# Column sums in four quarters of the array, maps placed and spread by DMA, and an iteration of 75 ticks instead of 83

## The chip, the cores and the metric

The kernel runs on one core of a Trainium2 chip. The metric is the device time of one execution in microseconds. Three executions of the kernel before took 13227.06 us in the median, 13216.12 at the least and 13255.0 at the most. The profile below is of one further execution.

## The reference, cut to what matters

An input of 32 images with 96 channels of 56 x 56 pixels goes through two blocks, all in float32.

```python
# block 0: an inverted bottleneck with 576 hidden channels
h = relu(bn(einsum('oc,bchw->bohw', w1, x)))       # 96 -> 576
h = relu(bn(dwconv3x3(h, wdw)))                    # depthwise
x = x + bn(einsum('oc,bchw->bohw', w2, h))         # 576 -> 96
# block 1
mag  = abs(rfft2(x)); fe = mag.mean(1)             # spectrum, its mean over channels
ca   = sigmoid(... pooled convolutions of mag ...) # one scale per channel
mean = x.mean(1);  l2 = sqrt((x*x).mean(1) + 1e-6)
s    = conv15x1, conv1x15 over [mean, l2, resize(fe)]
sa   = sigmoid(conv1x1(relu(conv3x3(s))))          # one map of 56 x 56
y    = x * ca * sa
freq = resize(abs(rfft2(y)).mean(1))
aux  = [y, 4 coordinate planes, freq]
offset, gate, y_base = conv3x3(aux)                # 18, 50 and 96 outputs
sampled = bilinear samples of y at 9 taps x 3136 places, by offset
z    = (1 - gate) * y_base + gate * einsum(sampled, def_w)
out  = relu(batchnorm(z, over all images) + x)
```

## The kernel before, in words

One iteration of a hand-written software pipeline works on four images at once. `new` and `old` go through block 0 ("expanding"), `at` goes through spectrum, attention, second spectrum and convolution ("attend"), and `sa` is sampled. Each engine runs the same list of **ticks** in order, and semaphores keep the engines together, so a tick has no fixed length. An iteration has `TICKS = N_TH + LAG_TURN` = 83 ticks. There are 35 iterations (`run`): i = -2 to 2 written out, a hardware loop with two iterations in its body, and the last four written out.

**Sampling.** An image has 75 parts of three taps and 128 places each (`N_TH`). GpSimd gathers a part with three indirect DMAs (L555) into one of six buffers of `gbuf`. VectorE interpolates part n at tick n+1 (`lerp`, L1238: three instructions on 192 columns, then three on 96). TensorE turns it at tick n+3 (L765), multiplies every third tick (`taps`, L773), VectorE mixes (L1246), TensorE turns the result (L778). Parts 0 to 74 of an image all lie in its own iteration, so ticks 76 to 82 have no interpolation.

**Expanding.** `expanding()` gives each tick its step of block 0. It starts for the next image at tick `START` = 73 and goes on to tick 72 of the following iteration. An image has 40 products "unit" on TensorE (L585 to L588), evacuated by ScalarE (L836, L848) through a single PSUM bank; 18 half-units of depthwise convolution with eight steps each on VectorE (L1106, 144 instructions of 784 columns), where ScalarE does the first tap (L861); and two sets of four products "project" (L599, ten matmul instructions each), which ScalarE evacuates (L825) and VectorE adds to x one tick later (L1116). `expand_schedule` spreads the 144 depthwise steps over two stretches of ages, in inverse proportion to VectorE's other work in each tick. No depthwise step lies between the stretches nor around the end, and there the products "project" stand: at ticks 22 to 25 and 68 to 71.

**Attention.** `attend_schedule` gives the ticks of `at` by hand: rows and columns of the first spectrum at ticks 0 to 10, channel sums, `energy0` at 15, `pooled` at 16 (L1135 and following on VectorE), the small maps to `spatial` at 21, `scale` at 22 to 27 (L1163), the second spectrum at 28 to 38 with the turned corners of y at 29 to 39 (L743, L963, L1175, L1178), `energy1` at 42, `resize1` at 43, the convolution at 45 to 67 (L753, 18 matmul instructions for each of 25 groups), and row numbers and weights at 69 to 72. VectorE does its part of each one tick later (`DVE_LAG`).

**Sums over channels before.** Means and mean squares take a product with a column of ones for each image row (L689): 112 matmul instructions for the means of an image and 112 for the squares, each with one output column. An energy takes 29 products that gather into one another's rows by a sliding one-hot matrix `pick` (L663, 58 instructions, twice per image). The map sa is spread over the 96 channels by 56 products with a broadcast column of the identity (L733, 112 instructions), and VectorE's `scale` reads it from PSUM.

SyncE issues all plain DMAs in the order of the ticks, and waits in that same order. After the pipeline a last pass reads z and x again, adds, and writes the output (from about 12848 us on).

Of the kernel before, what the change touches and what calls it, by code (L numbers as in the profile page):

```python
# [19 lines left out]
F32 = mybir.dt.float32  # L20
# [35 lines left out]
N_MEANS = 4  # L56
FFT_USES = 2 * 7 + 2 * 8
SMALL = ("means", "sums", "energy0", "resize", "along_w", "along_h", "squeeze", "conv3", "excite", "energy1", "resize1")
# [72 lines left out]
TICKS = N_TH + LAG_TURN  # L131
# [3 lines left out]
START = 73  # L135
MIDDLE = 31


def attend_schedule():
# [10 lines left out]
    put("means", N_MEANS, 0)  # L150
    put("sums", N_MEANS, 12)
    for tick, name in ((11, "squares"), (12, "root0"), (15, "energy0"), (16, "pooled"), (16, "resize"), (17, "along_w"), (18, "along_h"),
                       (19, "conv3"), (20, "squeeze"), (20, "logits"), (21, "excite"), (21, "spatial")):
        put(name, 1, tick)
# [14 lines left out]

def expanding(tick, new, old):  # L170
# [9 lines left out]
def expand_schedule():  # L180
# [4 lines left out]
    other = [1.8 if LAG_DVE <= t < N_TH + LAG_DVE else 0.2 for t in range(TICKS + DVE_LAG)]  # L185
    for t, name, _ in ATTEND:
        other[t + DVE_LAG] += {"rows_and_weights": 2.5, "corners": 0.4, "scale": 1.5, "cols0": 0.25, "cols1": 0.25, "pooled": 3.0}.get(name, 0)
# [51 lines left out]
BEFORE_SCALE = F_USE["rows1", "turn", 0]  # L239
assert all(name == "scale" or not uses(name, j) for st, name, j in ATTEND if 22 <= st < 28)  # L240


def build(nc, d, out):

    x1_d = nc.dram_tensor("x1_scratch", [N, C, PIX], F32, kind="Internal").ap()
    z_d = nc.dram_tensor("z_scratch", [N, C, FLAT], F32, kind="Internal").ap()
    freq_d = nc.dram_tensor("freq_scratch", [H, W], F32, kind="Internal").ap()
    corner_d = [nc.dram_tensor(f"corner_scratch{k}", [GRID, 4 * C], F32, kind="Internal").ap() for k in range(2)]

    with ExitStack() as ctx:  # L250
# [32 lines left out]
        smap = sb("smap", [W, 3, H])  # L283
# [31 lines left out]
        pick = sb("pick", [C, 2 * KW - 1])  # L315
# [28 lines left out]
        spec = abuf[0:C, :].rearrange("p (k h) -> p k h", h=H)  # L344
        hid = mag[:, 0:NT * GATC].rearrange("p (t c) -> p t c", c=GATC)
# [25 lines left out]
        s_pick = sem("s_pick")  # L371
# [22 lines left out]
        s_bc = sem("s_bc")  # L394
# [39 lines left out]
        def run(eng, iteration):  # L434

            def single(i):
                iteration(*(Img(None, k) if 0 <= k < N else None for k in (i + 2, i + 1, i, i - 1)))
# [3 lines left out]
            with eng.Fori(1, N // 2 - 2) as m:  # L441
                for p in range(2):
                    iteration(Img(m, 3 + p), Img(m, 2 + p), Img(m, 1 + p), Img(m, p))
            for i in range(N - 3, N + 1):
# [6 lines left out]
        def _(sp):  # L451
# [9 lines left out]
            def iteration(new, old, at, sa):  # L461
                for tick in range(TICKS):

                    t, rest = divmod(tick - LAG_TURN - 1, 3)
                    if sa is not None and rest == 0 and 0 <= t < NT and (t % 4 == 3 or t == NT - 1):
# [999 lines left out]
```

## Time and profile before

| what | us |
|---|---|
| time, median of 3 | 13227.06 |
| the profiled execution's own time | 13255.07 |
| its span (first to last instruction) | 13253.2 |
| VectorE (DVE) busy, share of the span | 79% |
| ScalarE (ACT) busy, share of the span | 39% |
| GpSimd (POOL) busy, share of the span | 60% |
| mean granted TensorE clock, 1 being the upper of its levels (2.4 GHz) | 0.783 |

An engine's busy time counts its own instructions without waits. PEld is TensorE's weight loads, which run beside its matmuls. One float32 matmul of the program appears as two matmul instructions. A row of a timeline merges neighbouring instructions of one line.

### The profile page before, as it was taken

To read this page: it belongs to the slowest core of one execution; us is meant where nothing else is said; L and a number is where in the kernel's file an instruction comes from. 1 tells how busy PE (TensorE), PEld (TensorE's weight loads), DVE (VectorE), ACT (ScalarE), POOL (GpSimd) and SP (SyncE) were. 2 spreads that over 40 slices of the span, in tenths; PEclk is the share of its full clock that TensorE was granted. 3 is DMA by queue.
4 is the path that set the end of the run, shared out by engine and by line. 5 is a ranking of instruction groups with operands and counts; after the bars stand their busy time and mean duration, and the time that the engine had idled before them with its cause. 6 is when DMAs were issued, how large, how long until landed. Compare 5 with 4: busy or idle time off the path is not lost.

```text
span 13253.2 us, 225759 instructions
## 1 busy us (share of the span) xinstructions
PE 11160.4 (84%) x72518; PEld 9166.9 (69%) x72518; DVE 10476.7 (79%) x23249; ACT 5229.4 (39%) x10057; POOL 7956.7 (60%) x7204
## 2 busy tenths in 40 slices
PE   4899888889888898988888898898888889889840
PEld 1677677777767777776777777677777767777730
DVE  6688888888888888888888888888888878887542
ACT  2434443434444343444444344434434443443212
POOL 0166666667666666666666666666666666667750
PEclk7788777878778777877878787777888777788755
DMA  0154444445444444444444444444454444444569
GB/s 19 41 154 135 137 136 121 143 137 153 132 137 136 127 142 140 143 140 136 134 132 141 144 142 135 138 128 134 140 151 141 135 138 129 136 138 149 161 182 288
DMA packets 625532, 1830.83 MB, mean 138 GB/s; under 512 B 134439, under 2 KB 244527, under 8 KB 608950
## 3 DMA queue, kind: packets, MB, share of 16 engines
q0 software_dynamic: 460800, 1416.04, 36.6%
q1 hardware_dynamic: 163516, 399.67, 9.6%
q8 instruction: 629, 10.31, 0.3%
q14 instruction: 587, 4.81, 0.1%
HBM read 1534.82 MB, written 280.37 MB: 137 GB/s over the span
## 4 chain that ended last, share of the span: by engine, by line
PE 56%; DVE 20%; issue 9%; ACT 6%; DMA 6%; POOL 3%; SPq 0%; DVEq 0%; ACTq 0%; POOLq 0%
PE bank L753 13%; PE bank L773 9%; DVE sums L1106 8%; PE bank L599 6%; PE bank L588 5%; PE bank L765 4%; DVE gbuf L1238 4%; PE bank L689 3%; PE bank L629 3%; POOL gbuf L555 3%; PE bank L663 3%; DMA xb<-x_scratch 2%; DMA corner_scratch<-cort 2%; PE bank L648 2%; DMA gbuf<-corner_scratch,rowi 2%
## 5 line engine op out<-in xcount | busy, mean ns | idle before, releaser
L555 POOL DMA_INDIRECT gbuf<-corner_scratch,rowi x7200 | 7956.5, 1105 | 4876.8 <-PE bank L765 2307.0
L1238 DVE SCALAR_TENSOR_TENSOR gbuf<-gbuf,wts 128x192 f32<-128x192 f32 (+1 forms) x14400 | 4417.7, 361 | 493.3 <-DMA gbuf<-corner_scratch,rowi 459.5
L1106 DVE SCALAR_TENSOR_TENSOR sums<-hbuf,wdw,sums 128x784 f32<-128x784 f32 x3072 | 3174.0, 1033 | 66.2 <-issue 34.4
L753 PE MATMUL bank<-wc,aux 102*128 102x164 f32 x14400 | 2188.5, 308 | 11.5 <-DMA aux<-freq_scratch 11.5
L753 PEld LDWEIGHTS bank<-wc,aux 102*128 102x128 f32 x14400 | 2105.0, 195 | 100.1 <-DMA aux<-freq_scratch 15.9
L773 PE MATMUL bank<-wd,samp 97*128 97x96 f32 x14400 | 2135.8, 314 | 19.9 <-ACT zc L996 19.8
L773 PEld LDWEIGHTS bank<-wd,samp 97*128 97x128 f32 x14400 | 2083.0, 231 | 39.8 <-ACT samp L985 32.5
L985 ACT ACTIVATE samp<-bank 96x384 f32<-96x384 f32 x2400 | 1162.5, 484 | 1894.1 <-PE bank L765 1881.9
L588 PE MATMUL bank<-xb,w1t 96*128 96x392 f32 (+1 forms) x2240 | 1399.1, 717 | 433.4 <-ACT hbuf L836 403.2
L765 PE MATMUL bank<-ident,gbuf 128*96 128x128 f32 x7200 | 1422.2, 313 | 168.8 <-ACT samp L985 106.2
L836 ACT ACTIVATE hbuf<-bank,scb 128x392 f32<-128x392 f32 (+1 forms) x1024 | 706.8, 690 | 1464.7 <-PE bank L588 994.0
L765 PEld LDWEIGHTS bank<-ident,gbuf 128*96 128x96 f32 x7200 | 896.2, 143 | 448.9 <-issue 318.4
L599 PE MATMUL bank<-dwo,w2t 128*96 128x392 f32 (+1 forms) x2560 | 1067.3, 560 | 125.7 <-ACT hbuf L836 83.9
L588 PEld LDWEIGHTS bank<-xb,w1t 96*128 96x128 f32 x2240 | 459.1, 255 | 734.9 <-ACT hbuf L836 695.0
L599 PEld LDWEIGHTS bank<-dwo,w2t 128*96 128x96 f32 (+1 forms) x2560 | 423.5, 181 | 721.2 <-issue 562.7
L1116 DVE TENSOR_TENSOR xb<-w2o,xb 96x392 f32<-96x392 f32 x256 | 143.7, 561 | 940.5 <-ACT w2o L825 940.5
L1106 DVE SCALAR_TENSOR_TENSOR sums<-hbuf,wdw,dwo 128x784 f32<-128x784 f32 x512 | 528.3, 1032 | 173.7 <-ACT dwo L861 167.1
L629 PE MATMUL bank<-dftw,turned 113*96 113x116 f32 (+1 forms) x3584 | 600.5, 328 | 53.9 <-ACT turned L881 38.0
L648 PE MATMUL bank<-dfth,turned 112*96 112x112 f32 x3712 | 510.5, 284 | 98.3 <-ACT cort L963 38.8
L629 PEld LDWEIGHTS bank<-dftw,turned 113*96 113x96 f32 (+1 forms) x3584 | 528.0, 216 | 89.0 <-ACT turned L881 53.9
L867 ACT ACTIVATE dwo<-dwo,scb 128x1568 f32<-128x1568 f32 (+1 forms) x320 | 499.2, 1560 | 228.0 <-DVE dwo L1106 227.8
L825 ACT ACTIVATE w2o<-bank,scb 96x392 f32<-96x392 f32 x256 | 172.3, 673 | 968.2 <-PE bank L599 968.2
(155 smaller groups left out, 12037.1 us busy)
## 6 DMA issues: line engine op xcount, KB each, us to landing
corner_scratch<-cort SPq DMA_DIRECT2D x416, 384.0 KB
gbuf<-corner_scratch,rowi POOLq DMA_INDIRECT x7200
gbuf<-z_scratch SPq DMA_DIRECT2D x32, 1200.0 KB, 12.9
xb<-in_x SPq DMA_DIRECT2D x32, 1176.0 KB
x_scratch<-xb SPq DMA_DIRECT2D x32, 1176.0 KB, 6.3
xb<-x_scratch SPq DMA_DIRECT2D x32, 1176.0 KB, 16.8
out<-dwo SPq DMA_DIRECT2D x32, 1176.0 KB, 8.4
z_scratch<-zc SPq DMA_DIRECT2D x192, 192.0 KB, 3.1
```

What stands on the lines that cost most here:

```text
L555: pool.indirect_dma_start(out=gbuf[:, k, 4 * a:4 * a + 4, :].rearrange("p a c -> p (a c)"), out_offset=None, in_=corner_d[sa.par], in_offs ...
L588: mm = pe.matmul(bank[:, 0:rows * W], w1, xb[:, ex.par, r * W:(r + rows) * W], start=True, stop=True)
L599: mm = pe.matmul(bank[0:C, 0:CH * W], lhs, rhs, start=(k == 0), stop=(k == KT - 1))
L629: mm = pe.matmul(bank[0:C, a * 2 * FQ1:(a + 1) * 2 * FQ1], turned[0:112 + f, j % 2, a, :], dftw57[:, :] if f else dftw[:, :], start=True, ...
L648: mm = pe.matmul(bank[0:C, a * 112:(a + 1) * 112], turned[0:112, g % 2, a, :], dfth[:, :], start=True, stop=True)
L753: mm = pe.matmul(bank[:, a * CO:(a + 1) * CO], aux[:, q:q + P], wc[:, tap, :], start=(tap == 0), stop=(tap == TAPS - 1))
L765: mm = pe.transpose(bank[0:C, a * P:(a + 1) * P], gbuf[:, k, 4 * a, :], ident[:, :])
L773: mm = pe.matmul(y_bank[:, 0:C], samp[:, k, tap, :], wd[:, tap, :], start=(tap == 0), stop=(tap == TAPS - 1))
L836: act.activation(hbuf[:, v % 2, r - HALF * s + 1:r - HALF * s + 1 + rows, 1:57], l0_bank[:, 0:rows * W].rearrange("p (r w) -> p r w", w=W) ...
L985: act.activation(samp[0:C, sa.slot(NT, t, 2), 3 * th:3 * th + 3, :].rearrange("p a q -> p (a q)"), s_bank[0:C, 0:3 * P], ACT.Copy).then_in ...
L1106: dve.scalar_tensor_tensor(out=ends if tap == TAPS1 - 1 else acc, in0=hb[:, top:top + QUART, dx:dx + W], scalar=wdw[:, k, tap + 1:tap + 2] ...
L1238: ins = dve.scalar_tensor_tensor(out=to, in0=step, scalar=wts[:, sa.par, t, THIRD * th + a, axis:axis + 1], in1=to, op0=ALU.mult, op1=ALU.add)
```

## The change

1. **Channel sums.** A new helper does four products with 32 columns of ones, each into its own quarter of the bank's partitions. Means, squares and energies all use it: four products of 392 columns for half an image (two halves for means, two for squares), four of 448 for an energy. ScalarE evacuates the bank, and SyncE issues four DMAs that put the four rows where the map needs them. The squares are written into the grid of `aux` instead of `abuf`.
2. **Spreading sa.** SyncE writes the map to DRAM, waits, and reads it back into 96 partitions of `abuf`. VectorE's `scale` waits for that and reads it from there; the 112 matmul instructions of L733 are gone.
3. **Order.** Maps are now row by row, so `along_h` comes ahead of `along_w`. `squares` moves from 11 to 10, means from 0 to 11, `energy0` from 15 to 13, `pooled` from 16 to 14.
4. **Ticks.** `TICKS` is 75, so the lags of sampling run over into the next iteration (`sampling`, with a fifth image `last`). Attention starts `AHEAD` = 8 ticks before the iteration (`attending`). `START` is 60, `MIDDLE` 28. There are 36 iterations. The other steps of attention keep their ticks in attention's own count, and so stand 8 ticks earlier in the iteration's.

```diff
-N_MEANS = 4
+N_MEANS = 2
-TICKS = N_TH + LAG_TURN
+TICKS = N_TH
-START = 73
-MIDDLE = 31
+AHEAD = 8
+START = 60
+MIDDLE = 28
...
+def attending(tick, at, old):
+    return (at, tick + AHEAD) if tick + AHEAD < TICKS else (old, tick + AHEAD - TICKS)
+def sampling(tick, lag, sa, last):
+    return (sa, tick - lag) if tick >= lag else (last, tick - lag + N_TH)
...
-    other = [1.8 if LAG_DVE <= t < N_TH + LAG_DVE else 0.2 for t in range(TICKS + DVE_LAG)]
+    other = [1.8] * TICKS
...
+        flat = {"means": abuf[:, 0:2 * CH * W], "sums": abuf[:, 2 * CH * W:4 * CH * W],
+                "energy0": abuf[:, 4 * CH * W:4 * CH * W + 8 * H], "energy1": abuf[:, FQ1 * H - 8 * H:FQ1 * H]}
...
+                            if name in ("means", "sums"):
+                                wait(sp, s_fev, im.at(N_F, F_USE[name, j] + 1))
+                                for q in range(4):
+                                    r = HALF * j + CH * q
+                                    sp.dma_start(smap[r:r + CH, 0 if name == "means" else 1, :],
+                                                 flat[name][32 * q:32 * q + 1, CH * W * j:CH * W * (j + 1)]).then_inc(s_map, 16)
...
+                            if name == "spatial":
+                                wait(sp, s_sa, im.at(1, 1))
+                                sp.dma_start(sa_d[:, :], samap[:, :]).then_inc(s_sab, 16)
+                                wait(sp, s_sab, im.at(32, 16))
+                                sp.dma_start(abuf[0:C, 0:PIX].rearrange("c (h w) -> c h w", w=W),
+                                             sa_d[None, :, :].broadcast_to([C, H, W])).then_inc(s_sab, 16)
...
-            def freq_sum(at, b, f):
-                wait(pe, s_root, at.at(2, f + 1))
-                for k in range(KW):
-                    mm = pe.matmul(b[0:KW, 0:H], pick[:, KW - 1 - k:2 * KW - 1 - k], magv[:, k, :], ...)
+            def channel_sums(bank, parts):
+                for q, src in enumerate(parts):
+                    mm = pe.matmul(bank[32 * q:32 * q + 32, 0:n], ones[0:C, 0:32], src, start=True, stop=True)
...
-                elif name == "scale":
-                    for a in range(8):
-                        mm = pe.matmul(b[0:C, a * W:(a + 1) * W], ident[0:H, h:h + 1].broadcast_to([H, C]), samap[:, :], ...)
...
                 elif name == "scale":
-                    wait(dve, s_bc, at.at(7, j + 1))
                     if j == 0:
+                        wait(dve, s_sab, at.at(32, 32))
```

## Rows read from the trace of the kernel before

**Rows 1.** Windows: stretch, its us, busy per engine (instructions), PE clock, DMA share, GB/s.
```profile
2569.20:10333.80 7764.60, 6891.09 (x45320) 5675.77 (x45320) 6443.91 (x14481) 3201.79 (x6260) 5003.13 (x4500) 0.80 0.46 138
11883.30:12237.50 354.20, 319.25 (x2195) 269.91 (x2196) 288.94 (x689) 145.16 (x295) 243.06 (x218) 0.83 0.48 143
12237.50:12559.10 321.60, 288.42 (x2088) 270.10 (x2087) 186.98 (x567) 98.86 (x240) 223.50 (x225) 0.76 0.53 158
0.00:627.30 627.30, 388.43 (x1822) 249.82 (x1822) 395.47 (x463) 206.02 (x312) 21.03 (x22) 0.78 0.10 28
```
**Rows 2.** Waits of DVE from 2569.2 to 10333.8: us in total, times, longest.
```profile
DVE xb L1116 <- ACT w2o L825: 561.1, 119, 8.3
DVE gbuf L1238 <- DMA gbuf<-corner_scratch,rowi: 187.6, 211, 3.7
DVE mag L1129 <- ACT sqb L907: 169.7, 90, 8.6
DVE cort L1175 <- ACT cort L963: 90.6, 102, 2.2
...
DVE mag L1135 <- PE bank L663: 63.1, 20, 4.0
```
**Rows 3.** Groups by line, same stretch: count, busy us, mean ns, idle before.
```profile
L663 PE MATMUL bank<-mag,pick 96*29 96x56 f32 x2320 | 216.1, 293 | 11.9 <-ACT smap L922 11.9
L733 PE MATMUL bank<-samap,ident 56*96 56x56 f32 x2240 | 212.4, 246 | 0.0
L689 PE MATMUL bank<-ones,abuf 96*56 96x1 f32 x2240 | 199.1, 223 | 15.8 <-ACT abuf L916 15.8
L689 PE MATMUL bank<-ones,xb 96*56 96x1 f32 x2240 | 184.6, 216 | 84.2 <-ACT turned L881 83.9
```
**Rows 4.** Timeline of PE, middle of one iteration: start us, us, what, idle before.
```profile
6163.93 6.30 PE L599 MATMUL bank<-dwo,w2t 128*96 128x392 f32 x10 [1.11 <-ACT hbuf L836]
6170.07 3.00 PE L733 MATMUL bank<-samap,ident 56*96 56x56 f32 x32
6176.16 5.32 PE L599 MATMUL bank<-dwo,w2t 128*96 128x392 f32 x10 [0.77 <-ACT hbuf L836]
```
**Rows 5.** Timelines of ACT and DVE, same stretch.
```profile
6162.53 0.33 ACT L949 ACTIVATE samap<-qmap,svec 56x56 f32<-56x56 f32 x1
...
6171.06 0.56 DVE L1116 TENSOR_TENSOR xb<-w2o,xb 96x392 f32<-96x392 f32 x1 [8.04 <-ACT w2o L825]
...
6197.33 0.56 DVE L1116 TENSOR_TENSOR xb<-w2o,xb 96x392 f32<-96x392 f32 x1 [3.14 <-ACT w2o L825]
```
**Rows 6.** Waits of DVE from 6151 to 6205 us.
```profile
DVE xb L1116 <- ACT w2o L825: 23.5, 4, 8.0
```
**Rows 7.** DMA issues (KB each, median us to landing), then a wait of SyncE.
```profile
gbuf<-z_scratch SPq DMA_DIRECT2D x32, 1200.0 KB, 12.9
x_scratch<-xb SPq DMA_DIRECT2D x32, 1176.0 KB, 6.3
...
SPq L489 <- DMA freq_scratch<-qmap: 51.6, 32, 2.2
```
**Rows 8.** Timelines of PE, then DVE, end of the same iteration.
```profile
6378.72 2.70 PE L753 MATMUL bank<-wc,aux 102*128 102x164 f32 x18
...
6384.53 3.62 PE L599 MATMUL bank<-dwo,w2t 128*96 128x392 f32 x10
...
6388.45 2.15 PE L773 MATMUL bank<-wd,samp 97*128 97x96 f32 x18
...
6388.98 0.56 DVE L1116 TENSOR_TENSOR xb<-w2o,xb 96x392 f32<-96x392 f32 x1 [1.35 <-ACT w2o L825]
6389.46 1.88 DVE L1238 SCALAR_TENSOR_TENSOR gbuf<-gbuf,wts 128x192 f32<-128x192 f32 x6
...
6404.17 0.56 DVE L1116 TENSOR_TENSOR xb<-w2o,xb 96x392 f32<-96x392 f32 x1
...
6420.69 1.04 DVE L1106 SCALAR_TENSOR_TENSOR sums<-hbuf,wdw,dwo 128x784 f32<-128x784 f32 x1 [4.76 <-ACT dwo L861]
```

More of the change, by code:

```diff
@@ L55 @@
 N_CV = -(-NT // 3)
-N_MEANS = 4
+N_MEANS = 2
 FFT_USES = 2 * 7 + 2 * 8
-SMALL = ("means", "sums", "energy0", "resize", "along_w", "along_h", "squeeze", "conv3", "excite", "energy1", "resize1")
+SMALL = ("means", "sums", "energy0", "resize", "along_h", "along_w", "squeeze", "conv3", "excite", "energy1", "resize1")
 N_F = 2 * FFT_USES + GT + N_CV + 2 * N_MEANS + len(SMALL) - 2
@@ L149, in attend_schedule @@
     put("cols0", 9, 5, 1.5)
-    put("means", N_MEANS, 0)
+    put("means", N_MEANS, 11)
     put("sums", N_MEANS, 12)
-    for tick, name in ((11, "squares"), (12, "root0"), (15, "energy0"), (16, "pooled"), (16, "resize"), (17, "along_w"), (18, "along_h"),
+    for tick, name in ((10, "squares"), (12, "root0"), (13, "energy0"), (14, "pooled"), (16, "resize"), (17, "along_h"), (18, "along_w"),
                        (19, "conv3"), (20, "squeeze"), (20, "logits"), (21, "excite"), (21, "spatial")):
@@ L180, in expand_schedule @@
 def expand_schedule():
-    other = [1.8 if LAG_DVE <= t < N_TH + LAG_DVE else 0.2 for t in range(TICKS + DVE_LAG)]
+    other = [1.8] * TICKS
     for t, name, _ in ATTEND:
-        other[t + DVE_LAG] += {"rows_and_weights": 2.5, "corners": 0.4, "scale": 1.5, "cols0": 0.25, "cols1": 0.25, "pooled": 3.0}.get(name, 0)
+        other[(t - AHEAD + DVE_LAG) % TICKS] += {"rows_and_weights": 2.5, "corners": 0.4, "scale": 1.5, "cols0": 0.25, "cols1": 0.25, "pooled": 3.0}.get(name, 0)
     weight = [1.0] * (PART0[KT] * TAPS1)
@@ L442, in run @@
                 for p in range(2):
[L443 to L444 removed]
+                    iteration(Img(m, 3 + p), Img(m, 2 + p), Img(m, 1 + p), Img(m, p), Img(m, p - 1))
+            for i in range(N - 3, N + 2):
                 single(i)
@@ L459, in _, with iteration @@
             sp.dma_start(xb[:, 1, :], d["x"][1]).then_inc(s_x, 16)
-            def iteration(new, old, at, sa):
+            def iteration(new, old, at, sa, last):
                 for tick in range(TICKS):
-                    t, rest = divmod(tick - LAG_TURN - 1, 3)
-                    if sa is not None and rest == 0 and 0 <= t < NT and (t % 4 == 3 or t == NT - 1):
+                    im, n = sampling(tick, LAG_TURN + 1, sa, last)
+                    t, rest = divmod(n, 3)
+                    if im is not None and rest == 0 and (t % 4 == 3 or t == NT - 1):
@@ L535, in _, with iteration @@
         def _(pool):
-            def iteration(new, old, at, sa):
+            def iteration(new, old, at, sa, last):
                 if sa is None:
@@ L1264, in statistics, with iteration @@
                     dve.tensor_copy(dst, bna[:, :]).then_inc(s_bn, 1)
-            def iteration(new, old, at, sa):
+            def iteration(new, old, at, sa, last):
                 for tick in range(TICKS):
@@ L1273, in iteration @@
                     for axis in range(2):
-                        if sa is not None and 0 <= tick - LAG_DVE < N_TH:
-                            lerp(sa, tick - LAG_DVE, axis)
+                        im, n = sampling(tick, LAG_DVE, sa, last)
+                        if im is not None:
+                            lerp(im, n, axis)
                         if axis < len(steps):
```

203 lines of the change are left out of this document (101 added, 102 removed).

## The prediction

> **What bounds the kernel now.** The table by engine comes first: TensorE and VectorE are both busy for about four fifths of the span, so neither is plainly the bound, and the question becomes where one waits for the other. The windows come second [rows 1]. The first one holds 4500 gathers, 225 per image, so exactly 20 iterations: 7764.6 / 20 = 388.2 us each. In one of them VectorE is busy for 322.2 us, TensorE for 344.6, GpSimd for 250.2. VectorE waits for 66.0 us, TensorE for 43.7. The reader should see that TensorE's 344.6 is no floor: its mean granted clock is 0.80, so part of it was done at 1.2 GHz, while VectorE's 322.2 is fixed.
>
> VectorE's waits come third [rows 2]. Per iteration: 28.1 us at the additions after "project", 9.4 for gathers, 8.5 and 4.5 at magnitudes and corners of the spectra, 3.2 at `pooled`. All but the gathers end with a product that TensorE delivered late. So VectorE sets the pace through most of the tick list, and TensorE sets it in a few crowded ticks. The timelines show these [rows 4, 5, 8]: "project" in the middle with the spreading of sa on top of it, and "project" at the end. A change pays only by what it takes out of those ticks, or if VectorE has more to do there.
>
> **What is removed.** The four groups of sums and spreading are busy for 216.1 + 212.4 + 199.1 + 184.6 = 812.2 us, 40.6 per iteration [rows 3]. Only some of it lies where VectorE waits:
>
> *Spreading sa, in the middle.* The first addition after "project" starts at 6171.06 and the last at 6197.33, 26.3 us apart [rows 5]. TensorE did 32 and then three times 16 of the removed instructions ahead of the last of those products, at 3.00 us for 32 [rows 4] that is up to 7.5 us. Without them, the last addition comes 7.5 to 8 us earlier, if VectorE gets there too. VectorE now has a new wait ahead of its first `scale`: sigmoid done at 6162.86 [rows 5], then 51.6 / 32 = 1.6 us [rows 7] for a small map to DRAM as `freq_scratch` takes, and 1.2 MB into 96 partitions. This spreading load isn't in the trace. The nearest rows of its size are 6.3 and 12.9 us [rows 7]. So the first `scale` starts between 6172 and 6178; before, it stood right behind the first addition, at 6171.6. From there VectorE has two scales (an addition's 0.56 each at least), then three rounds of interpolation, addition and scale (1.88, 0.56 and again 0.6 [rows 5, 8]): 10 us, or 6182 to 6188, no later than TensorE's last product at about 6189. I take the whole gain, -8 us. A landing of 20 us would leave about nothing; so -8 to +3. SyncE stands at the wait for the small map meanwhile, and behind it only the next z store, which nobody near waits for.
>
> The Trainium skill ("DMA: Bandwidth & Descriptors", section "Measured (HBM→SBUF, 128 partitions, SWDGE, issued from GpSimd)") has 6.15 us for 1 MB on idle engines. By that the new wait would end near the lower of my two ends; here the DMA engines are 46% busy [rows 1], and I hold to both.
>
> *Energies.* `pooled` waits 63.1 / 20 = 3.2 us for the 58 instructions of L663. Now 8 come two ticks before their user: -2.5 (0 to -3.2).
>
> *The rest* (means, squares, second energy) lies in ticks in which VectorE doesn't wait, and pays only through TensorE's lag: of 13.0 us at magnitudes and corners [rows 2] I take -3.
>
> **What is added.** 24 products in place of 58 x 2 + 112 x 3 instructions: 48 instructions of 392 or 448 columns. The nearest row is L599's: 3.62 us for ten of 392 columns, 0.36 each [rows 8]. One after another: 48 x 0.37 = 18 us, so TensorE would save 23; all four quarters at once: about 5, and it would save 36. No row of before has 32 columns of output in another quarter. It costs nothing in time either way, as they stand at ticks 3 to 5 and 34, where VectorE has three or four depthwise steps (1.04 us each) and interpolation (1.88) [rows 8], and TensorE a turned part and at most one unit; without that cover it is up to 18. ScalarE evacuates six wide banks in place of ten narrow ones, and is busy for 160 us of 388. SyncE issues 26 DMAs more; behind them stand z stores, which have ticks to spare. TensorE's `resize1` now waits one tick after `energy1` for an evacuation and four landings, which by the 1.6 us of a small map is 2 to 4 us; before, L663 alone took 216.1 / 40 = 5.4 there, without a wait of VectorE. So nothing.
>
> **75 ticks.** This removes no work. Before, interpolations stop for the last ticks of an iteration, and VectorE does 29 depthwise steps alone there. These now go to other ticks. Three things follow.
>
> First, the depthwise steps that fill ticks 37 to 53 are 2 or 3 per tick in place of 2, while TensorE has the same convolution there. VectorE's ticks grow from 3.9 us (two steps and an interpolation) towards 5, and gathers, which wait for TensorE's turned parts, come in time more often: -4 of 9.4. The boundary's own small waits, 1.5 of the 66.0, go: -1.5.
>
> Second, and against the change: the last four products "project" stood at ticks 68 to 71, after the convolution's end at 67. With `START` at 60 and `TICKS` - 6 = 69 as the end of the second stretch they stand at ticks 55 to 58, and the convolution now runs at 37 to 59. So "project" and five groups of convolution share four ticks, in which VectorE has no depthwise step. One tick of TensorE there is a product and a turned part, 3.9 (6384.53 to 6388.45), and a group of 2.7, in one of them two groups and before it `taps` of 2.0 [rows 8]. From the first to the last addition: 6.6 + 8.6 + 9.3 = 24.5 us. VectorE has 8 us of its own for it. Before, they were 15.2 us apart (6388.98 to 6404.17) and VectorE filled that with row numbers and weights. After the last addition VectorE must wait at `mix`, two ticks on, for `taps` of tick 60 behind two more groups: 4 us. The first addition waits too, for the groups of ticks 54 and 55: 5. In all 16 + 4 + 5 = 25 us of waits, where before the zone had about 9 (28.1 less the middle's 23.5 [rows 6], and some 4 of the 9.4 at gathers): +16. The wait of 4.8 for the next image's first tap behind it [rows 8] stays. The least that I can see is +8 (TensorE ahead when it gets there), the most +28 (its whole 25 again for late units).
>
> Third, the middle keeps its place: the first stretch ends at (60 + 28) mod 75 = 13, which is 21 in attention's count, as 104 mod 83 = 21 was. Means, squares and `energy0` crowd into ticks 3 to 5, under three or four depthwise steps.
>
> **The sum per iteration:** -8 - 2.5 - 3 - 4 - 1.5 + 16 = -3 us, 385.2 in place of 388.2.
>
> **The ends** [rows 1]. Up to the first interpolation 627.3 us pass, with TensorE busy for 388.4. One round of attention lies in it, which loses 23 to 36 us of TensorE and begins eight ticks earlier, beside block 0 alone: -35. The iteration of 321.6 us has TensorE busy for 288.4 and VectorE for 187.0, so TensorE and its 33 us of waits are its bound: 288.4 - 29 + 33 = 292, and the eight ticks moved out take some 7 more, -36. The iteration of 354.2 takes these in and loses part of its sums, -4. The last sampling and the last pass stay. Together -75.
>
> Total: 29 x (-3) - 75 = -162 against the profiled execution's 13255, that is 13093. That execution stood 28 us above the median of the runs, so the forecast is **13065 us**.
>
> **Rivals.**
>
> *A. "Project" against convolution costs more than the rest gives: slower.* The mechanism is the one above, with its price at the upper half. From +22 us on in place of +16 (75 / 29 = 2.6, and the 3 of the sum) the change loses. At +28 an iteration is 397, and the time 13065 + 29 x 12 = 13413. For it: TensorE has no slack in the convolution's stretch, and VectorE can't work ahead of an addition. Against: VectorE's heavier ticks before it let TensorE arrive early.
>
> *B. The clock.* In the middle the first product "project" took 6.30 us, the second 5.32 [rows 4], and 3.62 is the time at the end of the iteration [rows 8]: part of them ran at 1.2 GHz. If TensorE, with 30 us less to do ahead of it, stays there for all four, they take 2 x 3.62 = 7.2 each, 29 us in place of some 19 (6.3 + 5.3 + 3.6 + 3.6): +10, so 13355. The Trainium skill ("TensorE: Matmul & The Clock Gate", section "What's actually happening") says that activity releases the clock and idleness throttles it, which speaks for this rival; the second product is already shorter than the first, and the dense work ahead of both stays, which speaks against it.
>
> *C. VectorE nearly fills its ticks: much faster.* 66 us of waits shrink to about 43 because the moved depthwise steps fall into ticks in which VectorE waited, and "project" is met early: 365 us an iteration, 13065 - 29 x 20 = 12485. If ticks kept their length, (388.2 x 75 / 83 = 350.8), it would even be 12070, but that leaves 29 us of waits, and the four "project" ticks alone want that.
>
> *D. It isn't shorter at all.* The sums were hidden, the boundary was full of work, and zone and middle cancel: within 0.3%, which is about 40 us and what can be told from no change here.
>
> **How the numbers follow.** Forecast (12700 to 13187) 0.46; C 0.17; D 0.10; A 0.19; B 0.08. So faster 0.63, same 0.10, slower 0.27. The likeliest case's own range is 12800 to 13187. The range to hold 8 times in 10 leaves out the faster half of C and the slower half of A and B: 12560 to 13410.
>
> **What would show it.** Right: 385 us between first interpolations; VectorE's wait at the first four additions down from 23.5 to about 15, at the last four up from under 5 to about 20; `scale` starting within 15 us after the sigmoid; no wait at `pooled`. The quarters are seen in the starts of the four products. Wrong: middle additions waiting over 24 us at a clock of 0.5 (B), a wait for the spreading load that ends after the additions, or last additions without any wait (C).

## The result, and the profile after

| kernel | median of runs, us | against before, 95% interval | one iteration, us |
|---|---|---|---|
| before | 13228.99 | 1 | 388.2 |
| changed | 12799.42 | 0.9673 [0.9656, 0.969] | 374.1 |

The change makes the kernel 3.3% faster. The forecast was 13065 us, 1.2% faster: the right side, inside the range, but with little more than a third of the gain. The profiled execution's span fell from 13253.2 to 12796.0 us, by 457.2.

The changed kernel's windows have the same columns as those of before [rows 1]: stretch, its us, busy time of PE, PEld, DVE, ACT and POOL, PE clock, DMA share, GB/s. The first stretch is again 20 iterations; then come the next to last two iterations with sampling, the last sampling, and the start.

```profile
2483.20:9965.10 7481.90, 6219.37 (x37242) 4933.65 (x37241) 6418.22 (x14481) 3194.03 (x6180) 4992.80 (x4501) 0.82 0.50 146
11456.10:11803.80 347.70, 285.61 (x1841) 231.13 (x1840) 287.27 (x685) 144.56 (x292) 242.77 (x219) 0.85 0.51 150
11803.80:12103.20 299.40, 226.56 (x1548) 202.49 (x1546) 185.59 (x562) 89.76 (x215) 227.42 (x226) 0.77 0.59 174
12103.20:12385.80 282.60, 162.57 (x697) 135.48 (x697) 148.58 (x490) 42.35 (x98) 213.36 (x221) 0.50 0.54 159
0.00:620.00 620.00, 378.23 (x1514) 229.58 (x1514) 399.52 (x468) 218.26 (x330) 19.85 (x22) 0.78 0.11 30
```

An iteration takes 7481.9 / 20 = 374.1 us, 14.1 less. VectorE is busy for 320.9 of them and waits for 53.2, where it waited for 66.0. TensorE is busy for 311.0 in place of 344.6. The 29 iterations of full length account for about 420 of the 457 us. The start gives 7, the two special iterations 6.5 and 22, the last sampling takes 5 back, and the last pass, which the change doesn't touch, was 6.5 shorter.

VectorE's waits over the 20 iterations (us in total, times, longest), to be read against [rows 2]:

```profile
DVE xb L1148 <- ACT w2o L856: 514.7, 143, 6.6
DVE sums L1138 <- ACT dwo L892: 141.9, 20, 7.1
DVE zt L1278 <- PE bank L803: 92.6, 41, 2.8
DVE gbuf L1270 <- DMA gbuf<-corner_scratch,rowi: 75.5, 47, 3.3
DVE cort L1207 <- ACT cort L997: 60.5, 52, 4.1
DVE mag L1161 <- ACT sqb L938: 47.4, 67, 1.3
DVE aux L1195 <- DMA abuf<-sa_scratch: 30.8, 20, 4.4
```

Magnitudes went from 169.7 to 47.4, gathers from 187.6 to 75.5, corners from 90.6 to 60.5, and the 63.1 at `pooled` are gone. The additions after "project" hardly fell, from 561.1 to 514.7, although the middle lost 9 us per iteration: the end took nearly as much back. L1138 and L1278, the first tap's user and `mix`, wait more than before.

Tick by tick (every idle time of VectorE in the 20 iterations is put on its tick, by the order of the instructions in `kernel.py`, and the sum is divided by 20), VectorE's waits in the middle's ticks fell from 24.0 to 14.8 us per iteration, while around the last additions (ticks 55 to 62) they are now 28.5.

**The quarters run at once.** The timeline of PE shows two of the six groups of an iteration (start, us, what):

```profile
5118.20 0.87 PE L707 MATMUL bank<-xb,ones 96*32 96x392 f32 x8 [1.16 <-ACT aux L948]
...
5120.81 0.84 PE L707 MATMUL bank<-aux,ones 96*32 96x392 f32 x8
```

Eight matmul instructions of 392 columns end within 0.84 us at the upper clock, where ten of L599 took 3.62 [rows 8]. The four products start within 0.02 us of one another. In the part of an iteration in which TensorE was granted 1.2 GHz, the same eight took 1.54 us.

**The middle** in the timelines of ACT, SyncE and DVE of one iteration:

```profile
5171.83 0.33 ACT L983 ACTIVATE samap<-qmap,svec 56x56 f32<-56x56 f32 x1
...
5172.35 0.33 SPq L521 DMA_DIRECT2D sa_scratch<-samap  x1
5174.67 0.31 SPq L523 DMA_DIRECT2D abuf<-sa_scratch  x1
...
5180.68 0.56 DVE L1148 TENSOR_TENSOR xb<-w2o,xb 96x392 f32<-96x392 f32 x1 [5.57 <-ACT w2o L856]
5183.02 1.28 DVE L1195 SCALAR_TENSOR_TENSOR aux<-xb,vecs,abuf 96x448 f32<-96x448 f32 x2 [1.78 <-DMA abuf<-sa_scratch]
```

The small map to DRAM takes 2.3 us from one issue to the next, the spreading load 8.3 us from its issue to the first `scale`. That `scale` starts 10.9 us after the sigmoid's end; the forecast had 9 to 15. It waits for the load, 1.8 us here and 1.5 on average, and the wait stands behind a longer one for "project".

**The end** in the timelines of PE and DVE:

```profile
5371.07 2.77 PE L783 MATMUL bank<-wc,aux 102*128 102x164 f32 x18
5373.68 0.49 PE L795 MATMUL bank<-ident,gbuf 128*96 128x128 f32 x3
5374.01 2.15 PE L803 MATMUL bank<-wd,samp 97*128 97x96 f32 x18
5376.00 3.62 PE L641 MATMUL bank<-dwo,w2t 128*96 128x392 f32 x10
5379.55 5.28 PE L783 MATMUL bank<-wc,aux 102*128 102x164 f32 x36
...
5371.97 0.56 DVE L1148 TENSOR_TENSOR xb<-w2o,xb 96x392 f32<-96x392 f32 x1 [2.34 <-ACT w2o L856]
5376.20 0.32 DVE L1278 SCALAR_TENSOR_TENSOR zt<-bank,gate,ybase 128x96 f32<-128x96 f32 x1 [1.87 <-PE bank L803]
5380.44 0.56 DVE L1148 TENSOR_TENSOR xb<-w2o,xb 96x392 f32<-96x392 f32 x1 [3.93 <-ACT w2o L856]
5389.44 0.56 DVE L1148 TENSOR_TENSOR xb<-w2o,xb 96x392 f32<-96x392 f32 x1 [6.63 <-ACT w2o L856]
...
5405.01 1.04 DVE L1138 SCALAR_TENSOR_TENSOR sums<-hbuf,wdw,dwo 128x784 f32<-128x784 f32 x1 [7.10 <-ACT dwo L892]
```

TensorE has no gap here (busy for all of the 24.5 us from 5365.0 on, at a granted clock of 1.00): convolution (L783), turned part (L795), `taps` (L803) and "project" (L641) follow one another, and VectorE waits at three of the four additions, at `mix` and at the next image's first tap. This is the meeting that the forecast priced.

### The profile page after: what moved, and what is told of

Its sections match the earlier page's. It is cut to its first block, busy times and chain, and to the rows that moved or that the text cites. A ratio compares the mean times of both kernels' runs of the same rounds, so it can differ in the third digit from the quotient of the medians.

```text
span 12796.0 us, 200626 instructions
## 1 busy us (share of the span) xinstructions
PE 10059.3 (79%) x59590; PEld 7943.0 (62%) x59590; DVE 10441.8 (82%) x23247; ACT 5221.1 (41%) x9929; POOL 7937.8 (62%) x7204
## 4 chain that ended last, share of the span: by engine, by line
DVE 39%; PE 31%; issue 17%; ACT 6%; DMA 4%; POOL 1%; SPq 1%; DVEq 0%; ACTq 0%; POOLq 0%
DVE gbuf L1270 18%; DVE sums L1138 12%; PE bank L783 9%; PE bank L641 8%; PE bank L803 5%; PE bank L630 2%; DMA xb<-x_scratch 2%; DVE dwo L1138 2%; PE bank L795 2%; ACT hbuf L867 2%; POOL gbuf L597 1%; PE bank L773 1%; PE bank L671 1%; PE bank L690 1%; DMA corner_scratch<-cort 1%
## 5 line engine op out<-in xcount | busy, mean ns | idle before, releaser
L1138 DVE SCALAR_TENSOR_TENSOR sums<-hbuf,wdw,sums 128x784 f32<-128x784 f32 x3072 | 3175.3, 1034 | 34.5
L783 PE MATMUL bank<-wc,aux 102*128 102x164 f32 x14400 | 2215.2, 310 | 10.2 <-DMA aux<-freq_scratch 9.8
L783 PEld LDWEIGHTS bank<-wc,aux 102*128 102x128 f32 x14400 | 2115.6, 196 | 160.9 <-issue 78.4
L803 PE MATMUL bank<-wd,samp 97*128 97x96 f32 x14400 | 2205.0, 321 | 0.6 <-ACT zc L1030 0.6
L803 PEld LDWEIGHTS bank<-wd,samp 97*128 97x128 f32 x14400 | 2164.8, 238 | 10.0 <-issue 6.2
L795 PE MATMUL bank<-ident,gbuf 128*96 128x128 f32 x7200 | 1458.7, 320 | 421.3 <-ACT samp L1019 220.5
L630 PE MATMUL bank<-xb,w1t 96*128 96x392 f32 (+1 forms) x2240 | 1304.8, 673 | 312.8 <-ACT hbuf L867 255.3
L795 PEld LDWEIGHTS bank<-ident,gbuf 128*96 128x96 f32 x7200 | 937.7, 147 | 900.6 <-issue 657.8
L641 PE MATMUL bank<-dwo,w2t 128*96 128x392 f32 (+1 forms) x2560 | 1023.8, 541 | 105.9 <-ACT hbuf L867 76.9
L808 PE MATMUL bank<-ident,zt 128*96 128x128 f32 x800 | 268.4, 336 | 889.3 <-DVE zt L1278 877.9
L641 PEld LDWEIGHTS bank<-dwo,w2t 128*96 128x96 f32 (+1 forms) x2560 | 408.0, 174 | 655.7 <-issue 531.9
L808 PEld LDWEIGHTS bank<-ident,zt 128*96 128x96 f32 x800 | 108.6, 136 | 1006.7 <-DVE zt L1278 992.8
L1138 DVE SCALAR_TENSOR_TENSOR sums<-hbuf,wdw,dwo 128x784 f32<-128x784 f32 x512 | 527.5, 1030 | 251.2 <-ACT dwo L892 245.9
L671 PE MATMUL bank<-dftw,turned 113*96 113x116 f32 (+1 forms) x3584 | 551.7, 309 | 66.7 <-ACT turned L912 51.0
L671 PEld LDWEIGHTS bank<-dftw,turned 113*96 113x96 f32 (+1 forms) x3584 | 480.5, 199 | 110.0 <-ACT turned L912 63.5
## 6 DMA issues: line engine op xcount, KB each, us to landing
gbuf<-z_scratch SPq DMA_DIRECT2D x32, 1200.0 KB, 12.8
```

Of the source, the lines that this page charges most:

```text
L630: mm = pe.matmul(bank[:, 0:rows * W], w1, xb[:, ex.par, r * W:(r + rows) * W], start=True, stop=True)
L641: mm = pe.matmul(bank[0:C, 0:CH * W], lhs, rhs, start=(k == 0), stop=(k == KT - 1))
L671: mm = pe.matmul(bank[0:C, a * 2 * FQ1:(a + 1) * 2 * FQ1], turned[0:112 + f, j % 2, a, :], dftw57[:, :] if f else dftw[:, :], start=True, ...
L783: mm = pe.matmul(bank[:, a * CO:(a + 1) * CO], aux[:, q:q + P], wc[:, tap, :], start=(tap == 0), stop=(tap == TAPS - 1))
L795: mm = pe.transpose(bank[0:C, a * P:(a + 1) * P], gbuf[:, k, 4 * a, :], ident[:, :])
L803: mm = pe.matmul(y_bank[:, 0:C], samp[:, k, tap, :], wd[:, tap, :], start=(tap == 0), stop=(tap == TAPS - 1))
```

## The experiments

The theory after the result: what pays is the relief of TensorE, in more places than were priced, and the 75 ticks by themselves cost time. The rival: the 75 ticks pay too. "One iteration" in this table is the stretch of 20 iterations divided by 20, in the profiled execution; each ratio is against runs of the kernel before beside it.

| kernel | median, us | against before, 95% interval | one iteration, us |
|---|---|---|---|
| sums and spreading, 83 ticks | 12720.89 | 0.9604 [0.9575, 0.9634] | 370.9 |
| sums alone, 83 ticks | 12962.1 | 0.9778 [0.9752, 0.9804] | 380.3 |
| 75 ticks alone | 13489.13 | 1.0172 [1.0142, 1.0202] | 397.1 |
| changed, TensorE spreads sa | 13161.35 | 0.9932 [0.9911, 0.9953] | 385.5 |
| changed, first quarter four times | 12861.41 | 0.9697 [0.9666, 0.9728] | 374.9 |
| changed, START 64, MIDDLE 24 | 12574.48 | 0.9499 [0.9479, 0.952] | 367.1 |
| changed, START 66 | 12630.4 | 0.9536 [0.9519, 0.9553] | 368.7 |
| changed, START 64 | 12694.1 | 0.9584 [0.9566, 0.9602] | 372.3 |
| changed, START 66, MIDDLE 22 | 12694.99 | 0.958 [0.9556, 0.9604] | 371.2 |
| changed, START 65, MIDDLE 23 | 12847.4 | 0.9694 [0.967, 0.9718] | 376.4 |

**1. Sums and spreading on 83 ticks.** The changed kernel with the tick list of before.

```diff
-TICKS = N_TH
-AHEAD = 8
-START = 60
-MIDDLE = 28
+TICKS = N_TH + LAG_TURN
+AHEAD = 0
+START = 73
+MIDDLE = 31
...
-    return (sa, tick - lag) if tick >= lag else (last, tick - lag + N_TH)
+    return (sa, tick - lag) if 0 <= tick - lag < N_TH else (None, 0)
```

> The changed sums and the spreading by DMA, at their new places, but on the 83 ticks of before (START 73, MIDDLE 31, no attention ahead, parts of sampling only in their own iteration). Theory 1 (the relief of TensorE is what pays, and it pays in more places than forecast: the middle, pooled, and 6 us more at the second spectrum): 388 - 20 = 368 to 371 us per iteration, 12640 to 12760. Theory 2 (the 75 ticks pay too, so this half alone brings only about the 13.5 us that the forecast priced, less the part at gathers): 375 to 380 us per iteration, 12880 to 13000. Theory 3 (neither pays alone): over 13100.

Measured: 0.9604 [0.9575, 0.9634], faster than the whole change and within theory 1's range. The stretch of 20 iterations, with the columns of the windows:

```profile
2473.90:9891.20 7417.30, 6378.46 (x37240) 5027.03 (x37240) 6432.20 (x14482) 3212.00 (x6180) 5120.23 (x4500) 0.80 0.51 148
```

VectorE's waits in it:

```profile
DVE xb L1148 <- ACT w2o L856: 330.1, 101, 6.0
DVE gbuf L1270 <- DMA gbuf<-corner_scratch,rowi: 205.0, 218, 3.0
DVE mag L1161 <- ACT sqb L938: 91.6, 69, 3.8
DVE sums L1138 <- ACT dwo L892: 81.3, 30, 4.9
DVE cort L1207 <- ACT cort L997: 72.2, 78, 2.2
DVE aux L1195 <- DMA abuf<-sa_scratch: 64.2, 20, 4.2
DVE zt L1278 <- PE bank L803: 42.7, 51, 1.1
```

The iteration is 17.3 us shorter than before. So the new sums and the new spreading are worth more than the whole gain, and the tick list takes 3.2 back. The step from this kernel to the changed one is the price list of the 75 ticks, row against row, each difference divided by 20. Against them: additions +9.2, first tap +3.0, `mix` +2.5, together +14.7. For them: gathers -6.5, magnitudes -2.2, the spreading load -1.7, corners -0.6, busy time -0.7, together -11.7. The difference is 3.0 of the 3.2 us.

A row mixes places, though: 1.7 of the 9.2 at the additions lie in the middle, and `mix` waits for 4.6 in the zone and no longer for some 2 elsewhere. Tick by tick the zone of the last "project", with `mix` and the first tap behind it, waits for 28.5 us (ticks 55 to 62) where it waited for 12.7 (ticks 67 to 75): +15.8, so everything else gave back 12.6. Experiment 1 also keeps the new order of the small steps (point 3 of the change), and its own `START` and `MIDDLE` were not varied.

**2. The 75 ticks alone.** The kernel before, with the changed kernel's tick list, `attending`, `sampling` and fifth image, and the small steps at their old ticks.

```diff
-TICKS = N_TH + LAG_TURN
-START = 73
-MIDDLE = 31
+TICKS = N_TH
+AHEAD = 8
+START = 60
+MIDDLE = 28
...
-            def iteration(new, old, at, sa):
+            def iteration(new, old, at, sa, last):
...
-                    if sa is not None:
-                        if 0 <= tick - LAG_PE < N_TH:
-                            turn_samples(sa, tick - LAG_PE)
+                    im, n = sampling(tick, LAG_PE, sa, last)
+                    if im is not None:
+                        turn_samples(im, n)
```

> The old sums (L689, L663) and the old spreading on TensorE at their old places in attention's count, on the new 75 ticks with START 60, MIDDLE 28 and attention 8 ticks ahead. Theory 1: the four products project against the convolution cost 12 us or more, and the emptied boundary gives back under 6, so 390 to 398 us per iteration, 13200 to 13450. Theory 2: 380 to 386 us per iteration, 12950 to 13130. Theory 3 (the two halves need each other): about 388, 13150.

Measured: 1.0172 [1.0142, 1.0202], slower by 1.7%. The stretch and VectorE's waits, two views:

```profile
2627.70:10568.90 7941.20, 6929.09 (x45309) 5776.37 (x45308) 6436.12 (x14482) 3201.16 (x6259) 4854.96 (x4501) 0.79 0.47 135
```

```profile
DVE xb L1128 <- ACT w2o L836: 661.1, 152, 9.2
DVE zt L1258 <- PE bank L783: 304.1, 112, 9.0
DVE sums L1118 <- ACT dwo L872: 141.9, 20, 7.1
...
DVE gbuf L1250 <- DMA gbuf<-corner_scratch,rowi: 43.8, 47, 2.3
```

An iteration is 8.9 us longer than before, as theory 1 had it (the whole time is 39 us above its range): the rival falls. The gathers' wait is nearly gone (187.6 [rows 2] to 43.8), but `mix` waits for TensorE for 304.1 / 20 = 15.2 us in an iteration, with single waits of 9 us. Tick by tick, 8.4 of them stand at ticks 70 and 73. There the old means (ages 0 to 3 of an image, ticks 67 to 70 on this list) and the rows of the first spectrum now lie beside turned parts and `taps`; on 83 ticks they lay in the first ticks of an iteration, before the first `taps`. That the means are what `mix` waits for there is read from the list: moving them alone, with the old products, wasn't tried. So the shorter list costs 8.9 us with a loaded TensorE and 3.2 with a relieved one. The forecast had priced it at 16 - 4 - 1.5 = +10.5.

**3. The sums alone, on 83 ticks.** Experiment 1 with TensorE spreading sa as before.

```diff
+                elif name == "scale":
+                    if j == 0:
+                        wait(pe, s_fev, at.at(N_F, BEFORE_SCALE))
+                        wait(pe, s_sa, at.at(1, 1))
+                    wait(pe, s_y, at.at(7, j - 1) if j > 1 else 0)
+                    b = f_banks[j % 2]
+                    for a in range(8):
+                        h = 8 * j + a
+                        mm = pe.matmul(b[0:C, a * W:(a + 1) * W], ident[0:H, h:h + 1].broadcast_to([H, C]),
+                                       samap[:, :], start=True, stop=True)
+                    mm.then_inc(s_bc, 1)
...
-                            if name == "spatial":
```

> The changed channel sums alone, on the 83 ticks of before, with sa spread by TensorE as before. On 75 ticks the sums are worth 396.9 - 385.3 = 11.6 us per iteration and the spreading 385.3 - 374.1 = 11.2. On 83 ticks both together are worth 17.4. Theory (the old sums cost more on 75 ticks, since the means then fall on ticks 67 to 70 beside crowded depthwise steps): the sums alone give 6 to 7 us here, 381 to 382 per iteration, 13030 to 13090. Rival (they are worth 11 here too, and the spreading only 6): 377, 12880 to 12930.

Measured: 0.9778 [0.9752, 0.9804]; 380.3 us an iteration. VectorE's waits:

```profile
DVE xb L1151 <- ACT w2o L859: 476.2, 117, 7.1
DVE gbuf L1273 <- DMA gbuf<-corner_scratch,rowi: 230.7, 223, 3.3
DVE mag L1164 <- ACT sqb L941: 118.9, 77, 6.0
```

The new sums give 7.9 us, the spreading another 380.3 - 370.9 = 9.4. The forecast had 5.5 and 8; the run's own expectations, 6 to 7 and 11 for the sums, were both missed, the first by less. By tick, the sums took away the 3.2 of `pooled`, a wait of 3.0 at the magnitudes in tick 6, just behind the ticks that the old means had, and 2.8 at the first addition in the middle; gathers wait 2.2 more, 1.6 of that just ahead of this addition. Since the means also moved, from ticks 0 to 3 to ticks 11 and 12, this run can't tell what of it is their lower price and what their new place.

The spreading's 9.4 us don't all lie in the middle. Its ticks (22 to 27) wait for 5.5 us less than with TensorE's spreading, the new wait of 3.2 for the load included. The rest stands behind them, 2 us of it at corners and magnitudes of the second spectrum.

**4. The changed kernel with TensorE spreading sa.** The same edit as in 3, on 75 ticks.

> The changed kernel with sa spread by 56 products on TensorE again (as L733 before) and no DMAs for it. Theory 1 (what was taken off TensorE in the middle is what pays there): the four additions wait 23 to 25 us again in place of 13, so 9 us more per iteration, 13050 to 13100. Rival (the wait for the spreading load eats what TensorE gains): 12780 to 12850.

Measured: 0.9932 [0.9911, 0.9953], 385.5 us an iteration. VectorE's wait at the additions, 514.7 in the changed kernel:

```profile
DVE xb L1151 <- ACT w2o L859: 656.2, 150, 9.2
```

On 75 ticks the spreading by DMA is worth 385.5 - 374.1 = 11.4 us, 2 more than on 83, and the sums 397.1 - 385.5 = 11.6 in place of 7.9. In the middle's ticks the wait is 21.8 us with TensorE's spreading and 14.8 without, and in ticks 20 to 32 behind it 9.5 and 5.7. The cost was more than the 9 us expected. The second product "project" of the middle got shorter as well: on average 5.36 us before, 5.19 in this run, and 3.70 in the changed kernel:

```profile
5183.76 3.70 PE L641 MATMUL bank<-dwo,w2t 128*96 128x392 f32 x10 [0.77 <-ACT hbuf L867]
```

The two halves of the change help each other: the shorter list costs 8.9 us with neither, 385.5 - 380.3 = 5.2 with the new sums, and 3.2 with both. It costs something in all three.

**5. The first quarter four times.** Behind the four products of each of the six groups, the first part is multiplied three more times into the first quarter, with the same values. So a group holds one round of four products side by side and three products one after another, about as long as four in a row, and nothing changes but TensorE's work.

```diff
             for q, src in enumerate(parts):
...
+                for _ in range(3):
+                    mm = pe.matmul(bank[0:32, 0:n], ones[0:C, 0:32], parts[0], start=True, stop=True)
```

> The changed kernel with three more products of the first part into the first quarter behind each group of four, so that a group takes TensorE about four times as long (the results stay the same). Measures what it is worth that the quarters run at once. If the sums are covered, as forecast: 12800 to 12850. If TensorE's lag decides: 14 to 18 us of TensorE more per iteration, of which half shows, 13000 to 13100.

Measured: 0.9697 [0.9666, 0.9728], an iteration 0.8 us longer than the changed kernel's. The stretch, and the groups of the added line in it (count, busy us, mean ns):

```profile
2517.20:10014.90 7497.70, 6279.11 (x37957) 4921.38 (x37956) 6421.58 (x14482) 3201.75 (x6180) 4962.38 (x4500) 0.85 0.51 146
```

```profile
L709 PE MATMUL bank<-mag,ones 96*32 96x448 f32 x240 | 100.4, 556 | 0.0
L709 PE MATMUL bank<-xb,ones 96*32 96x392 f32 x240 | 91.0, 518 | 0.0
L709 PE MATMUL bank<-aux,ones 96*32 96x392 f32 x240 | 85.5, 492 | 0.0
```

The added products are busy for 276.9 / 20 = 13.8 us an iteration, TensorE as a whole for only 3.0 more (6279.11 against 6219.37), and its mean granted clock rose from 0.82 to 0.85. The time came out 11 us above the range expected for covered sums and far below the other. The sums do lie under cover, as forecast, and their running side by side isn't what the gain comes from.

**6 and 7. The last four products "project" elsewhere.** If the zone costs what the forecast said, moving "project" off the convolution must give some of it back. `START` sets where an image begins in the list; `MIDDLE` is changed with it where the middle is to stay at its tick.

```diff
-START = 60
-MIDDLE = 28
+START = 64
+MIDDLE = 24
```

> The changed kernel with START 64 and MIDDLE 24 in place of 60 and 28: the last products project move from ticks 55 to 58 to ticks 59 to 62, behind the convolution, and the middle stays at tick 13. Theory (the meeting of project and convolution is what the 75 ticks cost): waits of VectorE from tick 55 to 62, 28 us in the changed kernel, fall to the 15 us of before, 361 to 364 us per iteration, 12400 to 12500. Rival (the waits only move, since the convolution then has ticks with depthwise steps that TensorE can't follow, and units come late): 370 to 378 us, 12700 to 12900.

```diff
-START = 60
+START = 66
```

> START 66 and MIDDLE 28: project at ticks 61 to 64, clear of the convolution by two ticks, and the middle moves to tick 19, under the last steps of scale and the first of the second spectrum. Theory: the end's waits fall by 13 us, the middle's grow by up to 8, as rows and corners join project on TensorE: 366 to 372 us, 12550 to 12750. Rival (waits only move): 372 us or more, 12780 to 12950.

Measured: 0.9499 [0.9479, 0.952] and 0.9536 [0.9519, 0.9553], both faster than every kernel so far. The second is in its expected range; the first, at 367.1 us an iteration, lies between the 361 to 364 of its theory and the 370 to 378 of its rival. VectorE's waits with START 64 and MIDDLE 24:

```profile
DVE xb L1148 <- ACT w2o L856: 391.1, 138, 5.1
DVE gbuf L1270 <- DMA gbuf<-corner_scratch,rowi: 133.8, 134, 2.7
DVE mag L1161 <- ACT sqb L938: 127.5, 101, 3.7
...
DVE zt L1278 <- PE bank L803: 40.3, 32, 1.9
```

The additions fell from 514.7 to 391.1, `mix` from 92.6 to 40.3, and the first tap's wait from 141.9 to 3.3. By tick, the zone waits 13.2 us (ticks 58 to 62; 0.3 more at tick 63 and 0.2 at the first tap) where the changed kernel waits 28.5 (55 to 62). The middle is hardly changed at 14.3. Given back: gathers +2.9, and magnitudes +4.0, mostly at ticks 73 to 1. The zone's price is therefore shown by taking it away: 15.3 us fewer there, of which 7.0 are left in the iteration, since about as much came up elsewhere.

With START 66 alone the middle moves six ticks on, from tick 15 to 21, and meets the corners of the second spectrum:

```profile
DVE cort L1207 <- ACT cort L997: 166.0, 108, 3.1
```

That was 60.5. Ticks 15 to 26 wait for 31 us in place of 19, 12 more where up to 8 were expected. But ticks 57 to 66, with the last additions at 62 to 65, wait for less than 6, a gather at tick 67 for 2.7 and the first tap, now at tick 68, for 2.6. So two places of the list are paid for in one sum, and neither constant can be judged alone.

**8 to 10. The neighbours.** START 64 with MIDDLE 28, START 66 with MIDDLE 22, START 65 with MIDDLE 23.

```diff
-START = 60
+START = 64
```

> START 64 and MIDDLE 28: project behind the convolution, the middle at tick 17 in place of 13, so that the first addition comes well after the spreading load. Theory: as with MIDDLE 24 at the end, and in the middle the wait ahead of the first scale (1.5 us) goes while project meets rows1 and corners: 360 to 368 us, 12400 to 12600. Rival: 370 us or more.

```diff
-START = 60
-MIDDLE = 28
+START = 66
+MIDDLE = 22
```

> START 66 and MIDDLE 22: project at ticks 61 to 64, two ticks clear of the convolution's end, middle at tick 13. Theory (the end's remaining 13 us of waits in START 64 come from TensorE being late when project begins, and two more ticks let it catch up): 363 to 366 us per iteration, 12430 to 12540. Rival (72 depthwise steps in 20 ticks are too dense, TensorE's share there no longer fits or units come late): 368 to 374 us, 12600 to 12800.

```diff
-START = 60
-MIDDLE = 28
+START = 65
+MIDDLE = 23
```

> START 65 and MIDDLE 23, between the two others. Theory: 364 to 367 us per iteration, 12470 to 12580. Rival: 368 us or more, 12600 or more.

Measured: 0.9584 [0.9566, 0.9602], 0.958 [0.9556, 0.9604] and 0.9694 [0.967, 0.9718]; 372.3, 371.2 and 376.4 us an iteration. All three missed their theories and came out as their rivals had it. VectorE's wait at the first tap for START 66 with MIDDLE 22, then magnitudes and first tap for START 65 with 23:

```profile
DVE sums L1138 <- ACT dwo L892: 95.3, 20, 7.0
```

```profile
DVE mag L1161 <- ACT sqb L938: 191.8, 109, 3.7
...
DVE sums L1138 <- ACT dwo L892: 154.1, 21, 7.9
```

With START 64 and MIDDLE 28 the zone is cured as with 24 (12.1 us), but the middle, at ticks 19 to 22, waits for 27 us with the load in place of 14. One tick further than 64 brings back a wait of 7.7 us at the next image's first tap, of which 64 has 0.2; at 66 it is 4.8. Magnitudes, mostly at ticks 0 and 1, wait for 3.2 us more than with 64, and gathers for 1.8. The curve over START is 374.1, 367.1, 376.4, 371.2 for 60, 64, 65 and 66 with the middle in place: not smooth. That each step moves the last products and the first tap to other neighbours is plain from the list; why the first tap and the magnitudes wait so much longer at 65 than at 64 stays open. The best kernel of the study is START 64 with MIDDLE 24, 12574.48 us, faster than the one before by 5.0% and than the changed one by 1.8%.

## Why the forecast missed the size

The direction held, and so did most mechanisms; the size did not. The sum was -3 us an iteration, and -14.1 were measured. (The forecast gives two lower ends for its likeliest case, 12700 and 12800; the 12799.42 measured lie between them.)

| term, us per iteration | forecast | measured | from |
|---|---|---|---|
| sums (`pooled` and "the rest") | -5.5 | -7.9 | experiment 3 |
| spreading by DMA | -8 | -9.4 | experiments 1, 3 |
| zone of the last "project" | +16 | +14.7 | experiment 1 against changed |
| give-back of 75 ticks (gathers, boundary) | -5.5 | -11.7 | experiment 1 against changed |
| sum | -3 | -14.3 (-14.1 by the two stretches) | |

*The step that failed* is a term of the sum, put at less than half of what it measured: the give-back of the shorter list, the "First" of the forecast's three things that follow from 75 ticks. It had -4 at gathers and -1.5 at the boundary. Gathers alone gave 6.5, and magnitudes, corners, the spreading load and some busy time 5.2 more. Fuller ticks of VectorE give everyone else time, and the forecast credited that to one row of [rows 2] and left out the others. That the fuller ticks are what did it at each of these waits is read from the rows and wasn't tested by itself. This is 6.2 of the 11 us missed. The list still cost 3.2 us where the forecast had +10.5.

*The sums and "the rest"* were mis-sized by 2.4 us. `pooled` gave its 3.2. The -3 for magnitudes and corners came out too (2.5 at magnitudes, 0.4 at corners in experiment 3), but as a guess without a row by tick: it lay almost whole in tick 6, behind the old means. What the forecast had at nothing are the additions, 561.1 to 476.2, or -4.2 us, of which gathers and the first tap took 3.1 back.

*The middle.* The spreading gave 9.4 us for a forecast of 8, but not all where the forecast put it: 5.5 in the middle's own ticks on 83 ticks (7.0 on 75), and the rest mostly behind them, where the forecast had nothing. So the small miss of the sum is in part luck. The four additions there wait for 13.2 us, against a forecast of about 15, and `scale` starts 10.9 us after the sigmoid. The spreading load took 8.3 us to its first user, between the bounds of 6.3 and 12.9 [rows 7], nearer to the lower one. The Trainium skill ("DMA: Bandwidth & Descriptors", section "Measured (HBM→SBUF, 128 partitions, SWDGE, issued from GpSimd)") has 6.15 us for 1 MB as the busy time of the DMA engines; the measured one is above it, for 1.2 MB, from issue to first use, with the engines half busy (0.50).

*The zone* cost +14.7 by rows and +15.8 by ticks for +16, but not in the forecast's parts. The four additions are 23.6 us apart (5365.83 to 5389.44 in the timeline; forecast 24.5). `mix` rose by 2.5 in place of 4. The first of the additions doesn't wait, where the forecast had 5. The first tap's wait was to stay and rose by 3.0, to 7.1. The misses cancel. Rival A, with its point at +22, didn't come.

*The ends* were to give 75 us and gave some 37: the start 7.3 where 35 were expected, the two special iterations 6.5 and 22.2 where 4 and 36 were, the last sampling -5.2 and the last pass 6.5. At the start attention begins earlier, but the first interpolation still comes 620 us in. TensorE's busy time there is only 10 us less (388.43 [rows 1], now 378.23), although the sums and the spreading fell from 45.0 to 9.6, near the upper end of the 23 to 36 that the forecast had. What it overlooked is that the next image's first spectrum now begins in this stretch too: the lines of the spectrum are busy for some 17 us more.

*Rival B, the clock:* not seen. The mean granted clock of the 20 iterations rose from 0.80 to 0.82. In the middle the first product "project" takes 6.20 us on average (6.14 before), but the second 3.70 (5.36 before): with the spreading gone, it ran at the upper level, where it had stood between the two. *Rival C* named the right direction and overshot: it asked for 23 us fewer waits, 12.8 came. It would have come near with START 64, where VectorE waits for 45.5, though at 12574.48 us even that is some 90 above C's 12485.

## What to carry over

Where an engine is busy for four fifths, a relief pays wherever the other engine waits for it: list the waits by tick, not by line, and put each term on a tick. A shorter software pipeline isn't a gain by itself; here it cost 8.9 us an iteration until the loaded engine had been relieved, then 3.2, and only with a new place for the colliding step did it come out ahead (367.1 us, against 370.9 on 83 ticks). The constants of the 83 ticks weren't tried anew, so whether 75 ticks beat the best list of 83 isn't shown. After every change of the list's length its phase constants have to be tried again, in pairs, since each moves more than one meeting.

## What the hardware showed

*Products with 32 output columns in different quarters run side by side.* Four products of 392 columns, two instructions each, took 0.84 to 0.87 us at the upper clock, where ten instructions of the full 96 columns took 3.62 us one after another. The Trainium skill ("TensorEngine Tiling (Array Packing)", section "Key Properties") says that different tiles can execute in parallel; this trace agrees, for column groups with all 96 partitions of input.

*The rows of sums cost their queue more than the whole maps.* One kind of issue in the changed kernel, with its duration in ns (least, median, most):

```profile
L507 SPq DMA_DIRECT2D smap<-abuf x512: 695/696/1124, 328.3 to 11826.2; - x171
```

A row of sums of 1.5 KB, spread over 7 partitions, takes SyncE 0.70 us to issue; the small map (L521) and the spreading load (L523) take 0.33 and 0.31. The 16 issues of L507 and 8 of L515 at 0.65 us make 16 us of SyncE's queue an iteration. What sets 0.70 against 0.33 wasn't tested. None of VectorE's waits in the view of the changed kernel is for these rows; TensorE waits for the energies' rows 15 times in the whole run, for 30.5 us together.

*More work, faster clock.* In experiment 5 13.8 us of added products raised TensorE's busy time by only 3.0 us, and the mean granted clock rose from 0.82 to 0.85; the unchanged products of 448 columns at L707 fell from 823 to 570 ns on average. Where TensorE is granted 1.2 GHz for a part of the time, its busy time isn't what an edit will cost or return. The Trainium skill ("TensorE: Matmul & The Clock Gate", section "What's actually happening") says that activity releases the clock's throttle; this trace agrees, with 0.85 against 0.82.
